# Halo query as an extra column of the first query tile, and ten score maxima ahead of the first attention step

**Profile.** How to read it: one execution, slowest core, us unless ns; L and a number is a source line. 1 busy time by engine, 2 the same in 40 slices (tenths; PEclk the granted TensorE clock), 3 DMA queues, 4 the chain that set the end, 5 groups by cost and what they waited for, 6 DMA issues and landing times.

```text
span 67.2 us, 1854 instructions; the slowest of 8 cores (66.8 to 67.3 us)
## 1 busy us (share of the span) xinstructions
PE 59.9 (89%) x710; PEld 44.1 (66%) x710; DVE 46.5 (69%) x118; ACT 34.3 (51%) x73; POOL 30.5 (45%) x63
## 2 busy tenths in 40 slices
PE   0899978999999999979999999999999997979930
PEld 0899956989963236555566666666678865858920
DVE  2290199439997696397785787877955858969760
ACT  0160146696364030696586897958778952330400
POOL 5388636428979960202020283838685364030000
PEclk9999999999999999999999999999999999999999
DMA  0688623204899995610441332200000000000022
GB/s 0 95 143 228 148 80 93 74 0 117 190 141 248 179 130 64 181 49 16 107 88 70 46 118 61 104 6 0 11 0 11 0 0 0 0 0 0 0 78 78
DMA packets 5194, 4.96 MB, mean 74 GB/s; under 512 B 978, under 2 KB 4210, under 8 KB 5186
## 3 DMA queue, kind: packets, MB, share of 16 engines
q1 hardware_dynamic: 4578, 3.81, 27.1%
q0 software_dynamic: 320, 0.85, 5.3%
q10 hardware_dynamic: 288, 0.20, 2.3%
HBM read 2.18 MB, written 0.26 MB: 36 GB/s over the span
## 4 chain that ended last, share of the span: by engine, by line
PE 61%; DVE 12%; issue 11%; POOL 4%; ACT 4%; DMA 2%; POOLq 1%; DVEq 0%; ACTq 0%
PE ps_st L920 11%; PE ps_mx L899 10%; PE ps_pv L940 7%; PE ps_st L860 5%; DVE neg_max L630 4%; ACT probs L560 3%; PE ps_st L851 3%; PE ps_mx L851 3%; DVE v_aug L595 3%; DMA id_i<-ids 2%; PE ps_st L841 2%; PE ps_mx L887 2%; PE ps_bg L962 2%; PE ps_bg L851 2%; POOL rden L410 2%
## 5 line engine op out<-in xcount | busy, mean ns | idle before, releaser
L630 DVE TENSOR_REDUCE neg_max<-ps_mx 128x1 f32<-128x512 f32 x32 | 20.8, 684 | 6.5 <-PE ps_mx L899 6.5
L560 ACT ACTIVATE probs<-ps_st 128x1024 f32<-128x1024 f32 x16 | 16.1, 1020 | 2.6 <-PE ps_st L920 2.1
L831 PE MATMUL ps_mx<-ident_b 128*128 128x128 bf16 x110 | 8.6, 253 | 2.4 <-POOL ident_b L327 1.9
L899 PE MATMUL ps_mx<-k_stack,q_stack 96*128 96x512 bf16 (+1 forms) x30 | 9.8, 382 | 0.6 <-DVE neg_max L630 0.4
L831 PEld LDWEIGHTS ps_mx<-ident_b 128*128 128x128 bf16 x110 | 8.2, 117 | 2.6 <-POOL ident_b L327 1.9
L920 PE MATMUL ps_st<-q_stack,k_stack 98*128 98x128 bf16 x128 | 9.6, 220 | 0.0
L920 PEld LDWEIGHTS ps_st<-q_stack,k_stack 98*128 98x128 bf16 x128 | 7.8, 99 | 1.8 <-issue 1.6
L365 POOL CAST m_part<-neg_max 128x4 bf16<-128x4 f32 x8 | 1.5, 186 | 14.6 <-DVE neg_max L630 14.6
L940 PE MATMUL ps_pv<-probs,v_aug 128*32 128x128 f32 x192 | 7.5, 278 | 0.1
L940 PEld LDWEIGHTS ps_pv<-probs,v_aug 128*32 128x32 f32 x192 | 4.6, 109 | 2.6 <-issue 2.0
L899 PEld LDWEIGHTS ps_mx<-k_stack,q_stack 96*128 96x128 bf16 (+1 forms) x30 | 2.8, 96 | 4.2 <-DVE neg_max L630 2.2
(11 more groups left out here) (147 smaller groups left out, 106.3 us busy)
## 6 DMA issues: line engine op xcount, KB each, us to landing
wT<-w SPq DMA_DIRECT2D x6, 256.0 KB, 2.7
k_stack<-k_part SPq DMA_DIRECT2D x9, 128.0 KB, 3.1
q_stack<-q_part SPq DMA_DIRECT2D x10, 64.0 KB, 3.0
k_stack<-k_part POOLq DMA_DIRECT2D x2, 128.0 KB, 3.4
k_stack<-k_part ACTq DMA_DIRECT2D x1, 128.0 KB, 5.6
q_stack<-mT SPq DMA_DIRECT2D x8, 2.0 KB
out<-y SPq DMA_DIRECT2D x1, 128.0 KB, 1.7
out<-y SPq DMA_DIRECT2D x2, 64.0 KB, 1.5
```

What stands on the lines that cost most here:

```text
L560: nc.scalar.activation(probs[:, first:first + PAIR].rearrange("p h t q -> p (h t q)"), ps_st[s % 2][:].rearrange("p h t q -> p (h t q)"), ...
L630: nc.vector.tensor_reduce(neg_max[:, n:n + 1], ps_mx[n % 2][:], AX.X, ALU.max, negate=True).then_inc(mx_reduced, 1)
L831: mm(bank[:, 0:P], ident_b[:], ident_b[:], start=True, stop=True)
L899: mm(ps_mx[n % 2][:], q_stack[0:rows, head, own(t)], k_stack[0:rows, head, :], start=True, stop=True).then_inc(mx_ready, 1)
```

**Starting point.**

| what | before |
|---|---|
| time, median of 3 runs | 69.8 us (69.78 to 69.89) |
| the profiled execution: time | 69.28 us |
| the profiled execution: span of its slowest core | 67.3 us (66.8 to 67.3 over the cores) |
| busy share of the span: TensorE matmul, VectorE, ScalarE, GpSimd | 89%, 69%, 51%, 45% |
| share of the chain that ended last: TensorE, VectorE, "issue" | 61%, 12%, 11% |

**Reference program.**

```python
h = onehot(x) @ e                                    # (4, 512, 256); ids beyond the table give zero
n = layernorm(h)
q, k, v = (split_heads(n @ W.T) for W in (Wq, Wk, Wv))   # 16 heads of 16
h = h + softmax(q @ k.T / sqrt(256)) @ v             # per head, no mask
n = layernorm(h)
n_prev = n shifted by one token (zero ahead of the first)
xr, xk = mu_r * n + (1 - mu_r) * n_prev, mu_k * n + (1 - mu_k) * n_prev
out = h + sigmoid(xr @ W_r.T) * (relu(xk @ W_k.T) ** 2 @ W_v.T)
```

**Change tried.** The four one-column matmuls that projected the halo query on their own are gone. The halo token is the first column of the third token tile, so the projection of the first 128 query channels over the second token tile takes one column more, as that of the other 128 channels already did. It has to wait for the third token tile. So the key unit K0A now comes ahead of the query unit Q0 on TensorE, ScalarE and VectorE, the halo query is copied out in two pieces, and VectorE's second part of Q0 waits for the first piece. Ten maxima instead of eight stand ahead of the first step, with the same eight value matmuls spread among them, and each step then has two. Maxima 8 and 9 thereby use the short stack of 48 rows. ScalarE takes the halo's exponentials ahead of the two copies of the values.

```diff
-VALUES_AFTER = {(-1, 2): 2, (-1, 3): 1, (-1, 5): 1, (-1, 7): 2, (-1, 8): 2}
+VALUES_AFTER = {(-1, 2): 2, (-1, 3): 1, (-1, 5): 1, (-1, 7): 1, (-1, 8): 1, (-1, 9): 1, (-1, 10): 1}
-UNITS = ((WQ, 0, 0, TQ), (WK, 0, 0, TQ), (WK, 0, TQ, T - TQ), (WK, 1, 0, T), (WQ, 1, 0, TQ))
-Q0, K0A, K0B, K1, Q1 = range(len(UNITS))
+UNITS = ((WK, 0, 0, TQ), (WQ, 0, 0, TQ), (WK, 0, TQ, T - TQ), (WK, 1, 0, T), (WQ, 1, 0, TQ))
+K0A, Q0, K0B, K1, Q1 = range(len(UNITS))
-AHEAD = 8
-DONE_BY = [AHEAD, 11, 14, 16, 18]
+AHEAD = 10
+DONE_BY = [AHEAD]
-        halo_q_bank = unit_bank[Q1][:, TQ:TQ + NC]
+        halo_q_bank = {u: unit_bank[u][:, TQ:TQ + 1] for u in (Q0, Q1)}
...
             xT_out(2)
+            first_part(K0A)
+            xT_out(3)
             first_part(Q0)
-            xT_out(3)
-            first_part(K0A)
+            nc.scalar.copy(halo_q[:, 0:1], halo_q_bank[Q0]).then_inc(halo_q_ready, 1)
+            whole_out(K0A)
+            first_part(K0B)
             whole_out(Q0)
-            first_part(K0B)
-            whole_out(K0A)
             whole_out(K0B)
             first_part(K1)
             first_part(Q1)
-            nc.scalar.copy(halo_q[:], halo_q_bank).then_inc(halo_q_ready, 1)
+            nc.scalar.copy(halo_q[:, 1:2], halo_q_bank[Q1]).then_inc(halo_q_ready, 1)
...
             shared("mT", 0)
+            shared("halo_s", 0)
             v_out(0)
             v_out(1)
-            shared("halo_s", 0)
...
+            second_part(K0A)
+            dve.wait_ge(halo_q_ready, 1)
             second_part(Q0)
-            second_part(K0A)
...
-                extra = 1 if u == Q1 and (tile + 1) * P == TQ else 0
+                extra = 1 if u in (Q0, Q1) and (tile + 1) * P == TQ else 0
...
+            project(K0A, 0)
             project(Q0, 0)
-            project(K0A, 0)
-            project(Q0, 1)
+            project(K0A, 1)
             transpose_norm(2)
             transpose_norm(3)
-            project(K0A, 1)
+            project(Q0, 1)
             project(K0B, 2)
             project(K0B, 3)
-            halo_query(0)
```

More of the change, by code:

```diff
@@ L535, in _ @@
             first_part(Q1)
-            nc.scalar.copy(halo_q[:], halo_q_bank).then_inc(halo_q_ready, 1)
+            nc.scalar.copy(halo_q[:, 1:2], halo_q_bank[Q1]).then_inc(halo_q_ready, 1)
             whole_out(K1)
             whole_out(Q1)
-            act.wait_ge(halo_q_ready, 1)
+            act.wait_ge(halo_q_ready, NC)
             act.wait_ge(consts_loaded, 16)
@@ L542, in _ @@
                 nc.scalar.activation(halo_q_heads[:, c, :], consts[:, MASK0:MASK0 + QUAD], ACT.Copy,
-                                     scale=halo_q[:, NC - 1 - c:NC - c]).then_inc(halo_heads_ready, 1)
+                                     scale=halo_q[:, c:c + 1]).then_inc(halo_heads_ready, 1)
             fill(nc.scalar, 1, False, 0, 1, filled_max_other[1])
@@ L774, in _ @@
                 if n == 0:
-                    dve.wait_ge(halo_q_ready, 1)
+                    dve.wait_ge(halo_q_ready, NC)
                     second_part(Q1)
@@ L863, in values @@
                     last.then_inc(v_full, 1)
[L865 to L869, removed]
             def stack_filled(c):
```

**Predicted.** TensorE was taken to set the pace. Gains of 0.34 and 0.56 us, 0.90 at most, less the 0.34 turned into waiting and about 0.1 lost, left about 0.45 us: 69.4 us, from 68.9 to 70.0.

**After the run.** The kernel now needs 2.2% more time.

| what | before | after |
|---|---|---|
| time, median of 6 runs each | 69.94 us (69.78 to 71.02) | 72.94 us (71.36 to 73.65) |
| ratio, 95% interval | | 1.022 (1.0128 to 1.0311) |
| spans of the cores in the profiled execution | 66.8 to 67.3 us | 67.4 to 69.9 us |

The change made the kernel slower. The ratio compares only fast runs, those within 1.5% of the kernel's fastest in which no group of four cores lags at a lower granted clock; of after's six these are the two at 71.36 and 71.7 us. L895 of after is L899 of before (maxima), L916 is L920 (transposed scores), L862 is L860 (values).

The account below looks back on a forecast made before the run.

Parts of the forecast that it names:

- The four halo matmuls off TensorE's path, 0.34 us: Query projection on TensorE: four one-column matmuls leave the chain, 0.34 us; as a further column they cost almost nothing.
- The wait of 0.56 us in the first step goes: First step, third maximum there: TensorE's 0.56 us wait for VectorE's reduction goes, as TensorE has other work.
- The third maximum starts no earlier than before, about 0.1 us lost in all: First reader of the stacks: later query and key fills turn the 0.34 us into waiting and lose about 0.1 us more.
- Most of what remains reaches the end, since TensorE leads the later steps: Later steps: of the remaining gain, about 0.45 us, most reaches the kernel's end.
- The risk, a second masked query held up beside GpSimd: VectorE's 2.27 us operation, started later among more GpSimd subtractions, could hold up the maxima over 1 us: 70.1 us.
- The earlier halo exponentials only fill idle time of ScalarE: ScalarE, halo exponentials moved earlier: they only fill idle time; no size given.

Follow-up runs that it names:

- both waits removed: Against the kernel after: last two fills issued ahead of the second group's maxima, four value matmuls instead of two ahead of the third maximum; 69.96 us, ratio 1.0005.
- the two parts of the change alone: Order of units and halo column, eight maxima ahead (edit of after): 70.33 us; ten maxima ahead and earlier halo exponentials (edit of before): 71.88 us.

**Why the prediction was wrong.**

The prediction said faster, 69.4 us; the kernel took 72.94 us, outside its range of 68.9 to 70.0. **The main cause is a wait that it never looked for: the seventeenth score maximum, the first of the heads 8 to 15, waits for the last fill of the keys' stack.** It is 1.0 to 1.2 us on four of eight cores of the profiled run, and the kernel's time is that of its slowest core. Issuing the last two fills ahead of the second group's maxima, and nothing else, brought the kernel from 72.94 to 70.17 us. Of its six runs the two at 71.4 and 71.7 us come nearest to what the waits cost by themselves. In the other four, one to four cores had a granted clock of 0.972 to 0.976. In one trace of the kernel with ten maxima ahead alone it fell right behind this wait; but on one core of the run at 71.7 us it fell between 10 and 16 us, long ahead of it, and with both waits removed one core each had 0.968 to 0.974 in three of ten runs, while with the fills issued earlier and nothing else none was below 0.99 in ten. So how much of the median this wait costs by way of the clock is not shown. A second wait, of the third maximum for the first key fills, cost most of the rest: the new order of units alone took 70.33 us against 69.81. With both waits removed the kernel took 69.96 us, no different from before (ratio 1.0005).

Times "behind the first transposition" below count from that of the layer norm, since the cores do not start alike.

- *The four halo matmuls off TensorE's path, 0.34 us.* Mis-sized. The weight load for the masked scores of the first maxima starts 7.72 us behind the first transposition instead of 7.82 (medians): 0.1 us. The column more costs nothing, 0.68 us for four matmuls of 129 columns as for four of 128 before, but it waits for the third token tile, and the weight load ahead of it stood idle for 0.35 us.
- *The wait of 0.56 us in the first step goes.* The wait goes; its size was misread. 0.56 us is the idle time of the weight load there, and TensorE's matmul stood still for 0.42 us. From the third maximum to the fourth step only 0.22 us is won (13.07 to 12.85 us): the first step starts 1.0 us later behind the third maximum (7.56 us instead of 6.55), and the way from the first step to the fourth is 1.2 us shorter.
- *The third maximum starts no earlier than before, about 0.1 us lost in all.* The step was right in kind and far too small: 10.2 us behind the first transposition became 11.1 (medians), 0.9 us. It reckoned with GpSimd's key fill, which came as forecast (issued at 17.3 and landed at 20.9 us, less the 0.45 us by which this core began later). The one that landed last was SyncE's second, after as before: the query's first part came 1.0 us later, as forecast, but SyncE issues two query fills ahead of the two key fills, and that fill left at 17.86 us and took 4.11 us. Before the change too this fill had released the maximum, which started 0.09 us behind its landing on all eight cores, as it does now; so its delay counted in full.
- *Most of what remains reaches the end, since TensorE leads the later steps.* This is the step that failed. It took the fourth step's operands for granted. With ten maxima ahead the first step starts later, so do its exponentials on ScalarE, behind them the copy of the second group's maxima, and behind that SyncE's last two fills. The two maxima moved out of the first two steps shorten the way from there to the seventeenth maximum. From the last issue to its use there were 3.1 us before and 2.5 us now (core 0), and a landing takes 2.4 us at best. That shorter way, 0.6 us, is about one half of the wait. The other is that the fill landed after 3.6 to 3.8 us on the four cores that waited, and after 2.4 on the others, which did not wait.
- *The risk, a second masked query held up beside GpSimd.* It went the other way, 0.74 us instead of 2.27. (Its price did not add up either: over 1 us on top of 69.4 is over 70.4 us, not 70.1.) Before, the operation ended at 18.70 us, just behind a GpSimd subtraction that ended at 18.61; after, at 17.87, behind one that ended at 17.79. The Trainium skill's page "SBUF — State Buffer", section "SBUF: two separate sides", says that VectorE and GpSimd share a pair of ports that one instruction (of VectorE's, one that uses both ports) holds whole while the other is blocked. Both ends agree with it; no run took the two operations apart.
- *The earlier halo exponentials only fill idle time of ScalarE.* No run had them alone. ScalarE was idle for 2.62 us behind the first copy of the values, with its next work waiting for TensorE, so nothing speaks against it.

Not settled: the landing that the prediction could not have had from its rows, 3.6 to 3.8 us on some cores against 2.4 on others. It goes with one packet of the instruction queue, told below; what sets the time of that packet no run shows, and so none shows whether the change brought the two together or chance did.

**What to carry to other kernels.**

Moving work ahead of a stage moves every issue that stands behind that stage in some queue. Look for the last fill whose issue waits on the stage, and count from its issue to its first reader, by the slowest landing seen and not by the usual one: with 2.5 us in between, a landing of 2.4 us cost nothing and one of 3.8 us cost 1.2 us, and with 4.5 us or more in between even landings of 4.0 to 4.5 us were waited for on no core. In a queue that issues in order, what is ready goes ahead of what still waits, and work with operands at hand goes in front of a reader that must wait. When the time is that of the slowest of eight cores, a wait that strikes half of them counts in full.

**What the runs showed of the hardware.**

**A packet of instructions beside a fill.** The DMA queues of after in the stretch 32.5 to 32.75 us, core 2 and then core 0 (queue, packets, MB, share of 16 engines; then issues with KB and us to landing):

```profile
q8 instruction: 1, 0.02, 22.9%
q1 hardware_dynamic: 10, 0.00, 4.0%
...
k_stack<-k_part SPq DMA_DIRECT2D x1, 128.0 KB, 3.8
q_stack<-q_part SPq DMA_DIRECT2D x1, 64.0 KB, 2.7
```

```profile
q1 hardware_dynamic: 10, 0.00, 4.0%
...
k_stack<-k_part SPq DMA_DIRECT2D x1, 128.0 KB, 2.4
q_stack<-q_part SPq DMA_DIRECT2D x1, 64.0 KB, 2.0
```

In the 32 core traces of before, after and the two parts of the change alone, such a packet falls within 0.3 us of the issue of the last key fill on exactly the eight cores where that issue took 1.29 to 1.78 us. On the other 24 it comes at least 1 us earlier, and the issue took 0.58 to 0.60 us. In the two kernels that issue the last two fills ahead of the second group's maxima, three more fills of this kind landed after 4.0 to 4.5 us: their issue took 0.58 us as usual, and the packet came 1.1 to 1.7 us behind it, while the fill was under way. The other thirteen landed after 2.4 to 2.5 us. That the packet delays the issue or the landing is the likeliest reading, not a thing that a run took apart. The Trainium skill's page "Runtime: NRT & Kernel Launch", section "Instruction fetch mechanics", says that engines refill their instruction memory in blocks of 16 KiB through DMA, at a cost that is mostly hidden. The packet's 0.02 MB fits. On the eight cores, if the reading is right, the cost was not hidden: 1.2 to 1.4 us more to landing.

**The clock behind a wait.** With ten maxima ahead alone, a stop of TensorE of about 1 us (0.99 us) was followed by about 4 us at a granted clock of 0.54 to 0.61 on one core, and that core ended 1 us later than the other three that stopped. On those three, and on the four that stopped in the kernel after, the same kind of stop (1.04 to 1.24 us) left it at 1.00. What tells the one from the seven no run shows.
